# Two graph layers on one core: evictions and one-hots change engines, node rows in lagged chunks, divided sums in PSUM

**Profiler page.** How to read it: one execution, slowest core, us unless ns; L and a number is a source line. 1 busy time by engine, 2 the same in 40 slices (tenths; PEclk the granted TensorE clock), 3 DMA queues, 4 the chain that set the end, 5 groups by cost and what they waited for, 6 DMA issues and landing times. The chain is left out here.

```text
span 4209.2 us, 48781 instructions
## 1 busy us (share of the span) xinstructions
PE 3471.9 (82%) x11150; PEld 2023.1 (48%) x11150; DVE 2415.8 (57%) x5371; ACT 1678.5 (40%) x3581; POOL 2481.5 (59%) x2601
## 2 busy tenths in 40 slices
PE   6999899799999999986777777777657777777773
PEld 3444344455555555543343333333445555565552
DVE  9567767444444444444444444443748888778878
ACT  2744344222222222223333333334446656566552
POOL 1000000377777777777777777777377777777772
PEclk9999999999999999987777777776778888879886
DMA  5444343566666666674333333335155544455454
GB/s 182 162 158 157 131 157 149 194 205 205 205 205 204 205 205 204 204 153 114 111 111 112 111 111 111 112 111 96 54 156 142 141 138 138 138 136 144 139 131 101
DMA packets 251767, 625.34 MB, mean 149 GB/s; under 512 B 55893, under 2 KB 114537, under 8 KB 251618
## 3 DMA queue, kind: packets, MB, share of 16 engines
q0 software_dynamic: 119808, 330.72, 31.1%
q1 hardware_dynamic: 131810, 292.95, 19.1%
HBM read 395.40 MB, written 228.06 MB: 148 GB/s over the span
## 5 line engine op out<-in xcount | busy, mean ns | idle before, releaser
L536 POOL DMA_INDIRECT arena<-table,sidx x1664 | 1609.3, 967 | 1315.5 <-DMA table<-wreg 777.5
L856 PE MATMUL bank<-arena 128*128 128x257 f32 x3328 | 1191.3, 473 | 285.7 <-DMA arena<-table,sidx 197.5
L856 PEld LDWEIGHTS bank<-arena 128*128 128x128 f32 x3328 | 665.2, 222 | 899.7 <-issue 513.0
L840 PE MATMUL bank<-wreg,hT 128*128 128x512 f32 x1568 | 742.1, 595 | 9.8 <-ACT hT L647 9.8
L1263 DVE TENSOR_TENSOR arena<-arena,bank 128x257 f32 x832 | 352.1, 423 | 651.5 <-PE bank L856 590.8
L790 PE MATMUL bank<-wreg,hT 128*128 128x512 f32 x1568 | 698.5, 598 | 13.3 <-DMA wreg<-in_L_gnn_Wf 8.8
L1263 DVE TENSOR_TENSOR wreg<-wreg,bank 128x257 f32 x832 | 352.2, 423 | 591.7 <-PE bank L856 511.7
L653 ACT COPY wreg<-bank 128x512 f32<-128x512 f32 x392 | 229.7, 586 | 792.4 <-PE bank L840 792.4
L1400 DVE TENSOR_TENSOR arena<-arena,bank 128x264 f32 x832 | 355.8, 428 | 183.4 <-PE bank L947 166.8
L790 PEld LDWEIGHTS bank<-wreg,hT 128*128 128x128 f32 x1568 | 293.6, 193 | 347.3 <-issue 335.6
L840 PEld LDWEIGHTS bank<-wreg,hT 128*128 128x128 f32 x1568 | 294.3, 190 | 235.2 <-issue 187.8
(11 more groups left out here) (196 smaller groups left out, 3346.0 us busy)
## 6 DMA issues: line engine op xcount, KB each, us to landing
table<-wreg SPq DMA_DIRECT2D x392, 512.0 KB, 3.2
arena<-table,sidx POOLq DMA_INDIRECT x1664, 2.8
wreg<-locd SPq DMA_DIRECT2D x52, 512.0 KB
xin<-hTd SPq DMA_DIRECT2D x98, 128.0 KB, 2.5
hTd<-hT SPq DMA_DIRECT2D x49, 128.0 KB, 2.6
wreg<-segd SPq DMA_DIRECT2D x52, 96.5 KB
arena<-gtab,sidx POOLq DMA_INDIRECT x288, 2.8
xr<-in_x SPq DMA_DIRECT2D x5, 896.0 KB, 5.9
```

The costliest lines, as they stand in the source:

```text
L536: pool.indirect_dma_start(rows[:, t % 16, 0:D], None, table[s], bass.IndirectOffsetOnAxis(sidx[s][:, t:t + 1], 0)).then_inc(gathered[t % 1 ...
L840: mm = nc.tensor.matmul(bank[g % 2][:, :], hT[:, 0, c, :], wrel[:, 2 * g:2 * g + 2, c, :], start=(c == 0), stop=(c == 1))
L856: nc.tensor.matmul(bank[4 + u % 4][:, 0:DA], oh[:, u, :], rows[:, u, 0:DA], start=True, stop=True).then_inc(agg_done, 1)
```

**Starting point.**

| what | value |
|---|---|
| median of 3 runs | 4207.14 us (4205.66 to 4208.45) |
| the profiled execution | 4211.05 us, its span 4209.2 us |
| busy, share of the span | PE 82%, DVE 57%, ACT 40%, POOL 59% |
| 900 to 1500 us (second pass) | PE busy 594.28 us, DVE 259.71, ACT 141.52, POOL 447.58, granted clock 1.00 |
| 2400 to 2800 us (backward sums) | PE busy 310.04 us, DVE 169.56, ACT 143.59, POOL 302.81, granted clock 0.74 |
| 2980 to 2990 / 3010 to 3020 us (node rows) | granted clock 1.00 / 0.66 |
| DVE add of the sort (L1054, 128x512) | mean 693 ns |
| ACT eviction in the second pass (L653) | x392, mean 586 ns |
| DVE one-hots in the second pass (L1231, 128x1024) | 1.23 us each, two in a round of 21.1 us |

**Computes.**

```
h = relu(layernorm(x))
s = h @ loop_weight                                # 256x256
x = x + 2*s + self_bias \
      + mean over in-edges  of (h[src] @ Wf[type] + forward_bias)    # by destination
      + mean over out-edges of (h[dst] @ Wb[type] + backward_bias)   # by source
h = relu(layernorm(x))
g = (h @ W1).reshape(N, 8, 32)                     # attention layer, 8 heads
e = leaky_relu(a_src[src] + a_dst[dst]); alpha = softmax of e over the in-edges of dst
x = x + sum over in-edges of alpha * g[src] + bias
```

**Change tried.**

- Second pass: VectorE evicts the backward products and adds `bb` to them on the way (`take_relation`), where ScalarE copied them. So the table holds the backward bias, and the later term `has[1] * bb`, made by ScalarE (`scaled_bias`) and added by GpSimd, is gone.
- The forward one-hots are made by ScalarE (a Square with a bias, then a Relu), where VectorE compared; a negated copy of the places is made for it.
- `accb` is cleared in two parts and `acch` in four, between one-hots; before each was one operation.
- First pass: normalised rows are made two blocks ahead (one before), the second sort's turns begin at block 29 (28 before), that of block 31 is taken after relation group 2 and not 7, the weight loads are issued ahead of those of biases and attention, and `attention_columns` is at block 9 (2 before).
- Node rows: chunks of 3, six of 7, and 4 blocks; a chunk is normalised three blocks after its moments; four row buffers for the stores (two before). The shift of `sidx` is done before the backward sums, `minus_loc` after the node rows.
- End: VectorE takes 34 blocks and GpSimd 15 (37 and 12 before); VectorE works on two blocks at a time, with the quotients in PSUM and the inverses copied there.

```diff
-        for s, (b, twice) in enumerate(((5, 0), (28, 1))):
-            for i in range(self.TURNS - twice):
-                self.turns_at[s][b + i] = 2 if i < twice else 1
+        for b in list(range(5, 5 + self.TURNS)):
+            self.turns_at[0][b] = 1
+        for b in range(29, 48):
+            self.turns_at[1][b] = 2 if b in (29, 32) else 1
+        self.soon = (31,)
...
+def node_steps(nb, starts, behind):
+    ends = {b: c for c, b in enumerate(starts[1:])}
+    steps, ready, waiting = [], [], []
+    for i in range(nb + behind):
+        if i < nb:
+            steps.append(("finish", i))
+            if i + 1 in ends:
+                steps.append(("moments", ends[i + 1]))
+                waiting.append((i + behind, ends[i + 1]))
+        while waiting and (waiting[0][0] <= i or i >= nb):
+            c = waiting.pop(0)[1]
+            steps.append(("invert", c))
+            ready += range(starts[c], starts[c + 1])
+        if ready:
+            steps.append(("normalise", ready.pop(0)))
+    return steps + [("normalise", b) for b in ready]
...
+    PARTS = [0] + list(range(3, NB - 4, CH)) + [NB - 4, NB]
+    GROWS = 4
-    DVE_BLOCKS = NB - 12
+    DVE_BLOCKS = NB - 15
...
# GpSimd, node rows
-            for b in range(NB):
-                a = x_all[:, b, :]
-                pool.wait_ge(src_scaled, b + 1)
-                pool.tensor_tensor(a, a, rows[:, b % 8, 0:D], ALU.add).then_inc(src_bias, 1)
...
# ScalarE, second pass
+            def forward_one_hots(g):
+                half = oh[:, (g % 2) * HALF:(g % 2 + 1) * HALF, :]
+                if g:
+                    act.wait_ge(agg_done, RING + HALF * g - HALF)
+                for u in range(HALF):
+                    t = HALF * g + u
+                    nc.scalar.activation(half[:, u, :], iota_row[:, :], ACT.Square,
+                                         bias=fwd_minus_loc[t // 512][:, t % 512:t % 512 + 1]).then_inc(fwd_squares, 1)
+                act.wait_ge(fwd_squares, HALF * (g + 1))
+                nc.scalar.activation(half, half, ACT.Relu, bias=ones32[:, 0:1], scale=-2.0).then_inc(oh_ready, 1)
...
+            for g in range(HALVES):
+                forward_one_hots(g)
+                if g % 2 == 0 and g // 2 < NB:
+                    features_again(g // 2)
+                if g >= HALVES - 2:
+                    clear_backward_sums(g - (HALVES - 2))
...
# VectorE, first pass
-                if 0 < b < NB - 1:
-                    normalised_x(b + 1)
+                if b + 2 < NB:
+                    normalised_x(b + 2)
...
# VectorE, second pass
+            def take_relation(it, g):
+                if g % 2 == 0:
+                    dve.wait_ge(stage_out[g // 2 % 2], 16 * (2 * (NB + it) + g // 4))
+                    dve.sem_inc(pace, 1)
+                dve.wait_ge(rel_psum, 8 * (NB + it) + g + 1)
+                V.tensor_tensor(stage[:, g // 2 % 2, (g % 2) * 2 * D:(g % 2 + 1) * 2 * D].rearrange("p (r d) -> p r d", d=D),
+                                bank[g % 2][:, :].rearrange("p (r d) -> p r d", d=D),
+                                bias_rows[:, 2, :].unsqueeze(1).to_broadcast([P, 2, D]), ALU.add).then_inc(rel_copied, 1)
...
                         V.tensor_tensor(a, a, bank[4 + u % 4][:, 0:DA], ALU.add).then_inc(acc_free, 1)
+                        if nodes and u % 2:
+                            take_relation(it, 4 * h + u // 2)
...
# VectorE, end
-                for b in range(b0, b0 + n):
-                    r = af[:, b, :, 0:F_HEAD]
-                    xb = x_all[:, b, :].rearrange("p (h f) -> p h f", h=H)
-                    link(V.tensor_tensor(r, r, rden[:, b, :].unsqueeze(2).to_broadcast([P, H, F_HEAD]), ALU.mult))
+                for b in range(b0, b0 + n, 2):
+                    m = min(2, b0 + n - b)
+                    r = bank[4 + pair % 4][:, 0:m * D]
+                    pair += 1
+                    xb = xr[:, b * D:(b + m) * D]
+                    link(V.tensor_tensor(r.rearrange("p (b h f) -> p b h f", h=H, f=F_HEAD), af[:, b:b + m, :, 0:F_HEAD],
+                                         inverse[:, b * H:(b + m) * H].rearrange("p (b h) -> p b h", h=H).unsqueeze(3).to_broadcast([P, m, H, F_HEAD]), ALU.mult))
                     link(V.tensor_tensor(xb, xb, r, ALU.add))
```

More of the change, by code:

```diff
@@ L113, in build @@
     assert NB % CH == 0
-    NCH = NB // CH
+    PARTS = [0] + list(range(3, NB - 4, CH)) + [NB - 4, NB]
+    NP = len(PARTS) - 1
+    GROWS = 4
     FIRST = [0, 1] + list(range(CH, NB + 1, CH))
@@ L251, in build @@
         back_minus_loc = [v[:, :, :, :].rearrange("p a c n -> p (a c n)") if v is hT else v[:, :, :].rearrange("p a d -> p (a d)") for v in (hT, xh)]
+        att_rows = sb("att_rows", [P, 2, D], F32)
+        fwd_minus_loc = [att_rows[:, :, :].rearrange("p j d -> p (j d)"), xh[:, :, :].rearrange("p a d -> p (a d)")]
         adst = wl[:, :, :].rearrange("p c o -> p (c o)")[:, 0:NB * H]
         w1x = sb("w1x", [P, 2, DH + H], F32)
-        att_rows = sb("att_rows", [P, 2, D], F32)
-        grow = [att_rows[:, :, :].rearrange("p j d -> p (j d)")[:, 0:DH], sb("grow", [P, DH], F32)[:, :]]
+        grow = [rows[:, j, :] for j in range(GROWS)]
         def scratch(name, shape):
@@ L302, in build @@
         ast_free = sem("ast_free")
+        fwd_minus = sem("fwd_minus")
+        fwd_squares = sem("fwd_squares")
         oh_ready = sem("oh_ready")
@@ L326, in build @@
         n_grow = sem("n_grow")
[L327 to L330, removed]
+        n_out = [sem(f"n_out{j}") for j in range(GROWS)]
         out_bias = sem("out_bias")
@@ L400, in _ @@
                 sp.dma_start(raw[0:EP, j, :], a.rearrange("(p w) -> p w", w=EW)).then_inc(loaded, 16)
+            for g in range(2, GR):
+                load_w(g)
+            load_x(2)
             sp.dma_start(wl[:, :, :], wloop.rearrange("(c i) o -> i c o", i=P)).then_inc(w_all, 16)
@@ L408, in _ @@
                 sp.dma_start(att_rows[:, j, :], b.rearrange("h f -> (h f)").partition_broadcast(P)).then_inc(w_all, 16)
-            for g in range(2, GR):
-                load_w(g)
-            load_x(2)
             def table_rows(s, it):
@@ L464, in _ @@
                 sp.wait_ge(n_grow, 2 * b + 2)
-                sp.dma_start(gtab[b * P:(b + 1) * P, :], grow[b % 2]).then_inc(n_out[b % 2], 16)
+                sp.dma_start(gtab[b * P:(b + 1) * P, :], grow[b % GROWS]).then_inc(n_out[b % GROWS], 16)
             sp.wait_ge(x1_done, 1)
@@ L551, in _ @@
                 pool.tensor_tensor(a, a, bias_rows[:, 3, :], ALU.add).then_inc(out_bias, 1)
-            for j in range(2):
-                pool.wait_ge(n_out[j], 16 * ((NB + 1 - j) // 2))
+            for j in range(GROWS):
+                pool.wait_ge(n_out[j], 16 * len(range(j, NB, GROWS)))
             pool.wait_ge(idx_ready, 1)
             pool.wait_ge(x1_done, 1)
-            pool.wait_ge(src_bias, NB)
             pool.wait_ge(agg_done, 2 * T + RING)
@@ L631, in _ @@
                         features(b + 1)
-                    if g == 2 and len(turns) == 2:
+                    if g == 2 and (len(turns) == 2 or b in plan.soon):
                         take_turn(*turns[0])
-                    if g == 7 and turns:
+                    if g == 7 and turns and b not in plan.soon:
                         take_turn(*turns[-1])
@@ L639, in _, with features_again @@
                         take_segments(b - plan.segments - 1)
-                    if g == 4 and b % CH == 3 and b // CH + 2 < NX:
+                    if g == 4 and b % CH == 2 and b // CH + 2 < NX:
                         deviations(b // CH + 2)
-            act.sem_inc(hT_again, 1)
-            with act.Fori(0, NB) as it:
+            def forward_one_hots(g):
[8 more added lines that the diff above has]
+                nc.scalar.activation(half, half, ACT.Relu, bias=ones32[:, 0:1], scale=-2.0).then_inc(oh_ready, 1)
+            def features_again(it):
                 act.wait_ge(hT_in, 16 * (it + 1))
@@ L647, in _, with clear_backward_sums @@
                 nc.scalar.copy(hT[:, 0, :, :].rearrange("p c n -> p (c n)"), xin[:, :]).then_inc(hT_again, 1)
[L648 to L658, removed]
+            def clear_backward_sums(j):
+                if j == 0:
+                    for k in range(2):
+                        act.wait_ge(stage_out[k], 16 * 4 * NB)
+                    act.wait_ge(rel_psum, 16 * NB)
+                mid = NB * DA // 2
+                nc.scalar.memzero(accb[:, 0:mid] if j == 0 else accb[:, mid:NB * DA]).then_inc(accb_zero, 1)
+            act.sem_inc(hT_again, 1)
+            act.wait_ge(fwd_minus, 1)
+            for g in range(HALVES):
[4 more added lines that the diff above has]
+                    clear_backward_sums(g - (HALVES - 2))
             def back_one_hots(g):
@@ L670, in _ @@
             act.wait_ge(back_minus, 1)
+            ZERO = NB * DH // 4
             for g in range(HALVES):
                 back_one_hots(g)
-            act.wait_ge(accf_folded, 1)
```

(97 more changed lines are left out.)

**After the run.** New time over old: 0.9837, so faster.

The kernel takes 4138.49 us (median of four runs, 4136.13 to 4141.98) against 4207.8 us before: ratio 0.9837, 95% interval 0.982 to 0.9854. That is 69 us less, where 53 us less were forecast.

What follows compares the result with a forecast made beforehand. The prediction gave each stretch its own limit: TensorE in the relation passes, GpSimd in the backward gather, VectorE in the node rows. Gains of 16 + 0 + 25 + 12 = 53 us gave 4154 us, range 4134 to 4178.

Steps and rivals of the forecast that it cites:

- The second pass: Second relation pass: TensorE busy 594 of 600 us, neither VectorE nor ScalarE becomes the limit; 0 us gained.
- The strongest way to the slower side: Relation groups: evictions queued behind VectorE's waiting additions hold TensorE back, adding 78 us, near 4232 us; slower given 0.03.
- The first pass: First relation pass: normalising further ahead, later turns and earlier weights return about 16 us of TensorE's waits.
- The node rows: Node rows: VectorE is the chain; without waits for GpSimd's bias adds and square roots, about 25 us less.
- The lower clock that was feared: Node rows: a lower granted clock could keep 5 to 10 us of the gain.
- The end: Tail from 4162 us: 74 VectorE operations become 34, 42 us become about 27, counted as 12 us gained.
- The price: Tail: about 0.7 us for each of 34 VectorE operations, as a 512-wide add of the sort costs 693 ns.
- the 3 us that were counted: Tail: 6.4 MB of output must leave in that time, so only 12 us counted where 42 become about 27.

**Why the prediction was right in its total and wrong in two of its steps.**

The kernel became 69 us faster, 53 were forecast, and the measured 4138.5 us lie inside the range of 4134 to 4178. The gain is made of four parts that the traces separate: 27.0 us in the node rows, 21.7 us in the second pass with the forward sums, 13.4 us at the end, 7.7 us in the first pass. That the total lies in the range is in part luck: an uncounted 21.7 us stands beside 8 us counted too much, and with the first pass as forecast the time would be near 4130 us, below the range.

**The second pass: forecast 0, measured 21.7 us. This is the step that failed.** The prediction put this stretch at 0 because TensorE is busy 594 of 600 us there and no other engine becomes the limit. But in every round TensorE's first product needs the next features, which ScalarE copies into place, and this copy stood in ScalarE's queue behind the eviction of the round's last products, 586 ns long. Moving the evictions to VectorE let the copy start as soon as the last product was done; the round (one block of products) went from 21.13 to 20.70 us, and 49 rounds of 0.43 us are 21 us. With nothing changed in the kernel before but the order of that copy and that eviction, the stretch fell from 1114.1 to 1092.3 us (1092.4 after the whole change), and the kernel from 4214.96 to 4192.88 us on that chip. So this part does not depend on which engine evicts or makes the one-hots. The page of the kernel before had the clue: 9.8 us of idle time ahead of the products of this pass (L840), released by ScalarE's copy. That is 0.20 us a round, where the product starts 0.37 us late, so the idle time shown is about half of what was lost. "Consistent bubbles", a gap that repeats on the engine that should be saturated, can mean, says the Trainium skill, page "Perfetto Trace Analysis", section "Optimization Strategy", that there is not enough SBUF or PSUM for the next tile. Here the trace has such a gap in every round. This pass has one buffer `hT`, so the copy has to wait for the last product, but another order on the queue closed the gap without a second buffer.

**The strongest way to the slower side did not occur.** Evictions queued behind VectorE's additions were priced at 0.2 us in each of 392 groups. In the kernel after TensorE is busy all 600 us from 900 to 1500 us, with VectorE at 332 and ScalarE at 217.

**The first pass: forecast 16 us, measured 7.7. This term was mis-sized.** The prediction took 16 us for three edits together, out of 27 us that TensorE waits for weights, for normalised rows after the first block's and for sort pieces. All its waits up to 760 us fell only from 51.4 to 45.5 us. The earlier weights saved nothing that a run can show: with the weights loaded behind the biases and attention's inputs again the first pass took 784.5 us, 783.8 after. With the new order, waits of 8.8 us for weights and 3.5 us for an eviction turned into 0.6 and 14.8 us, because the eviction waits for the first table store, issued at 36.8 us behind all loads. The waits of 9.9 us for normalised rows and 7.1 us for a sort piece, which end at 451 and 476 us, have one cause: VectorE works on the second sort without a pause, busy 9.72 of the 10 us from 441 to 451 us and 6.83 of the 7 us from 469 to 476 us. After the change 8.8 and 2.8 us of waits for pieces remain. With rows one block ahead again the pass took 787.1 us, and with the second sort's turns at the blocks of before 793.3 us, against 783.8 after and 791.5 before. So the later turns gain with either distance, and rows two blocks ahead gain nothing without them. The 3.3 us that they add to the later turns come from one run, where kernels with one and the same first pass differ by up to 2 us.

**The node rows: forecast 25 us, measured 27.0. The mechanism was right.** VectorE is the chain, and it no longer waits for GpSimd (9.9 us before) or for square roots (8.3 us). With only the node rows' old chunks of seven blocks and their order put back the stretch took 94.6 us, so 9.6 us belong to the chunks and 17.4 us to the rest: the bias that went into the table, the moved index work and the four row buffers. That the bias is most of it is read from rows and was not run alone: 9.9 us of waits for GpSimd's adds are gone, and the 49 updates take 23.5 us and not 27.9. The lower clock that was feared did not last: the granted clock is 0.50 (1.2 GHz) from 2922 to 2930 us, where TensorE has no work yet, 0.67 and 0.74 in the next two stretches of 10 us, and 1.00 (2.4 GHz) from 2950 to 3005 us, with TensorE busy 50.6 of 55 us. Before it was 0.66 from 3010 to 3020 us and 0.83 from 3040 to 3050 us, with TensorE busy 7.1 and 6.5 of 10 us.

**The end: forecast 12 us, measured 13.4. The price was right, and in part by luck.** VectorE's 34 operations take 695 and 686 ns, where 0.7 us were forecast. That price came from an add of the sort, beside which GpSimd is idle (busy 0.00 us from 40 to 760 us in the kernel before), and the prediction gave no reason why it should hold with GpSimd at work beside it. It holds only with the PSUM operands, which the prediction did not name. With quotients and inverses back in SBUF, still two blocks at a time, the end was 8.9 us longer, VectorE's operations took 989 and 955 ns and GpSimd's 1070 and 1007 ns instead of 618 and 678. So two thirds of the gain is that VectorE no longer reads two SBUF operands beside GpSimd; fewer operations and the new shares are the smaller part. The output stores took back 3.5 us, near the 3 us that were counted: the span ends 8.8 us after VectorE's last operation starts (4128.5 us), where it was 5.3 us before the change.

The 3.0 us of the backward sums are not explained. The kernels made from the one after take 1045.3 to 1049.1 us there, the kernel before and the one with only its copy moved 1049.4 and 1050.3 us, so most of it may be what differs between runs.

**What to carry to other kernels.**

In this kernel a busy share of 99% left room, and so it may elsewhere when a short wait repeats in every round: measure from start to start across the change of rounds, and ask what stands ahead of the releasing instruction on its own queue. An operation that the critical engine needs next belongs ahead of an eviction that has slack. Waits with one common cause are one term of the sum. A load made earlier did not help here, as the store behind all loads, for which TensorE waits next, came no earlier.

**What was not expected of the hardware.**

- VectorE and GpSimd at the end: with two SBUF operands on VectorE one operation of each engine takes a common step of 1.06 us (two steps from 4105.45 to 4107.56 us), where they take 0.69 and 0.62 to 0.68 us when VectorE has an operand in PSUM. The Trainium skill, page "SBUF — State Buffer", section "SBUF: two separate sides", says that a VectorE operation with two SBUF inputs and a GpSimd operation that reads SBUF take a shared pair of ports for the whole instruction, and that the other one fully blocks. The traces agree that the two slow each other and that a PSUM operand on VectorE avoids it. They do not agree with the price: 0.69 + 0.62 = 1.31 us is an estimate of a step by that rule, from the durations with a PSUM operand, and the measured step is 1.06 us. Two steps, from the timeline of the kernel with the quotients in SBUF:

```profile
4105.45 1.05 DVE L1515 TENSOR_TENSOR arena<-arena,wreg 128x512 f32<-128x512 f32 x1
4105.92 1.06 POOL L593 TENSOR_TENSOR arena<-arena,wreg 128x256 f32<-128x256 f32 x1
4106.54 0.99 DVE L1516 TENSOR_TENSOR xr<-xr,arena 128x512 f32<-128x512 f32 x1
4107.06 1.01 POOL L595 TENSOR_TENSOR xr<-xr,arena 128x256 f32<-128x256 f32 x1
```

- Of the 15.2 us that TensorE waits for the very first block, in either kernel, 10.5 us (10.3 before) are VectorE's copy of two numbers a partition, which ends with GpSimd's clearing of `accf` beside it (the rows are of the kernel after). That the clearing is the cause is not shown: no run put it elsewhere.

```profile
3.44 10.60 POOL L554 MEMSET arena<- 128x12593 f32 x1
3.58 10.48 DVE L1058 COPY mv<-mvs 128x2 f32<-128x2 f32 x1
```
